# Layer 0 rows interleaved and loaded at once, and full tiles of the upper layers in plain fp32

## The chip, the cores and the metric

The kernel runs on one core of a Trainium2 chip. The metric is the device time of one execution in microseconds (us). The core has five engines with their own instruction streams, which wait for each other through semaphores: TensorE (PE: matmuls; its weight loads are shown apart as PEld), VectorE (DVE), ScalarE (ACT), GpSimd (POOL) and SyncE (SP, which here only issues DMAs). All DMAs share 16 DMA engines.

## The reference

Thirty-nine embedding rows of 16 numbers are gathered for each of 1024 samples; then come three layers of a compressed interaction network, each a contraction over all pairs of an input field h and a field k of the layer before, and a small multilayer perceptron (MLP).

```python
e = jnp.stack([tbl_0[ids[:, 0]], ..., tbl_38[ids[:, 38]]], axis=1)      # 1024 x 39 x 16, fp32
...
x0 = xk = e
for idx, (W, b) in enumerate([(w0, b0), (w1, b1), (w2, b2)]):           # W: 39 x fk x 128
    z = jax.nn.relu(jnp.einsum('bhd,bkd,hks->bsd', x0, xk, W) + b[None, :, None])
    if idx != 2:
        xk = z[:, :64, :]
        direct.append(z[:, 64:, :])
    else:
        direct.append(z)
h = jnp.concatenate([jnp.sum(jnp.concatenate(direct, axis=1), axis=-1), dense_ctx], axis=1)
h = jnp.maximum(h @ W_top1 + b_top1, 0.0)
h = jnp.maximum(h @ W_top2 + b_top2, 0.0)
y = h @ W_top3
```

## The kernel before

The batch is cut into 32 steps of 32 samples, so that a step has N = 512 columns (32 samples by 16 dimensions). For a step i the kernel does this:

- **Gather and store.** POOL gathers the rows (L301), and SP writes them to a scratch tensor in DRAM, x0_scratch[i], with one row of 512 columns for each field, and the first fields once more behind the last (`store`, L230 to L237), so that any run of consecutive fields can be read, around the end too.
- **Layer 0** uses that the contraction is symmetric: only 20 shifts between h and k are needed. `load_shifts` (L239 to L248) loads x0_shift, 117 partitions (3 slots of 39 fields) by 7 tiles, and x0_rep, the unshifted fields repeated in the 3 slots. Each of the three slots has its own two DMAs; a slot has 7 consecutive shifts, the last one 6. POOL multiplies the two (`products0`, L304), and PE contracts the 7 tiles (`layer0`, L321) in plain fp32.
- **Layers 1 and 2** use x0_pair, 128 partitions by 20 tiles: in each tile two fields of x0, each broadcast over 64 partitions. It is loaded from x0_scratch in 5 parts of 4 tiles (`load_pairs`, L250), has two buffers (even and odd steps), and is used by layer 1 of step i and then by layer 2 of step i. DVE multiplies a part with the rectified output of the layer below, which ACT has put twice into a PSUM tile (`products`, L561; prod is a ring of 8 groups of 2 tiles). PE contracts the 10 groups of a layer (`layer`, L340).

There are two kinds of group. In a **plain** group (0, 2, 4, 6, 8) PE multiplies the fp32 product with fp32 weights, two PE instructions for each tile in the trace (L351). In a **split** group (1, 3, 5, 7) ACT rounds the product to fp32r (`round_high`, L453), DVE subtracts that from the product (`low_parts`, L585), and PE does three fp32r matmuls for each tile: high by high weights, high by low weights, low by high weights (L358, L359, L363). The last group, 9 (TAIL), has one plain tile (L367) and one half tile, which is split in a way of its own (L370, L372). On DVE the low parts of a part stand behind the products of the **next** part.

The order of work is written out by hand on every engine. In a slot k, PE does layer 0 of step k, layer 2 of step k-2, layer 1 of step k; DVE does the products of layer 2 of k-2 and of layer 1 of k. SP issues, in this order, the store of step k+1, parts 0 and 1 of the pairs of step k, the shifts of step k+1, and parts 2, 3 and 4 of the pairs of step k. Of these, a part of the pairs waits until DVE has made the layer 2 products of step k-2 from the same buffer (L252), and the shifts wait until PE has used the layer 0 tiles of step k (s_used0, L242), since x0_shift has one buffer.

## Time and profile before

| | before |
|---|---|
| median of 3 runs, lowest, highest | 1501.34, 1498.09, 1523.99 us |
| the profiled execution | 1505.35 us |
| its span, first to last instruction | 1503.3 us |
| busy: PE, DVE, POOL, ACT | 87%, 75%, 46%, 32% |
| DMA traffic | 234.59 MB, 156 GB/s over the span |
| mean granted TensorE clock | 0.944 of full |

Times of the trace are counted from the span's start. A busy share is an average over the whole span; what sets the length of a step is read from the waits inside one.

### The profile page before, as it was taken

What the parts mean: (1) busy time and instruction counts of PE and PEld (TensorE: products, weight loads), DVE (VectorE), ACT (ScalarE), POOL (GpSimd) and SP (SyncE); (2) the same over time, 40 slices, a digit from 0 to 9 for tenths busy, and PEclk for the clock granted to TensorE, in tenths of its full rate; (3) what the DMA queues carried; (4) which work ended last, traced back from release to release, by engine and by line L of the source; (5) the groups of instructions that cost most, each with busy time, mean ns of one, the idle gap of its engine ahead of it and who ended that gap; (6) DMA issues with size and microseconds to landing.
All of it is one profiled execution on the core that took longest, in us unless ns stands there. A gap on an engine that the chain in (4) does not pass through costs nothing.

```text
span 1503.3 us, 11041 instructions
## 1 busy us (share of the span) xinstructions
PE 1310.0 (87%) x3640; PEld 704.5 (47%) x3640; DVE 1131.9 (75%) x740; ACT 480.3 (32%) x578; POOL 695.0 (46%) x567
## 2 busy tenths in 40 slices
PE   0768988889988988999988899988889989889979
PEld 0334444444544444554444455544445544445546
DVE  1565877777887877788876778877778888778983
ACT  1122332233332333333332333322333333233434
POOL 6607466544455644445654444555444455522000
PEclk9979999999999999999999999999999999999989
DMA  6988777788777778877777977777787777777510
GB/s 152 184 192 169 155 161 156 142 183 176 155 157 156 166 146 188 168 152 169 166 161 140 189 169 157 165 156 150 159 190 177 154 165 166 158 160 159 136 37 1
DMA packets 65859, 234.59 MB, mean 156 GB/s; under 512 B 23706, under 2 KB 34735, under 8 KB 45674
## 3 DMA queue, kind: packets, MB, share of 16 engines
q1 hardware_dynamic: 53034, 231.19, 69.6%
q0 software_dynamic: 11264, 2.70, 2.6%
q8 instruction: 29, 0.48, 0.2%
q10 hardware_dynamic: 1504, 0.01, 0.1%
q14 instruction: 28, 0.23, 0.1%
HBM read 229.97 MB, written 3.81 MB: 156 GB/s over the span
## 4 chain that ended last, share of the span: by engine, by line
DMA 37%; PE 34%; DVE 15%; SPq 8%; issue 4%; POOL 2%; DVEq 0%; ACT 0%
DMA x_pair<-x_scratch 34%; PE z_ps L351 13%; DVE prod L570 9%; PE z_ps L327 8%; DVE low L585 5%; PE z_ps L363 4%; SPq L254 3%; PE z_ps L358 2%; PE z_ps L359 2%; SPq L248 2%; SPq L246 2%; DMA x_scratch<-emb 2%; POOL emb L301 2%; PE z_ps L367 1%; SPq L235 1%
## 5 line engine op out<-in xcount | busy, mean ns | idle before, releaser
L570 DVE TENSOR_TENSOR prod<-x_pair,x_dup 128x2048 f32<-128x2048 f32 x320 | 730.1, 2282 | 295.5 <-DMA x_pair<-x_scratch 244.0
L351 PE MATMUL z_ps<-prod,w_p 128*128 128x512 f32 x1280 | 641.7, 626 | 17.3 <-ACT direct L477 9.2
L309 POOL TENSOR_TENSOR x_shift<-x_shift,x_rep 117x512 f32<-117x512 f32 (+1 forms) x210 | 289.6, 1415 | 578.1 <-DMA x_rep<-x_scratch 578.1
L453 ACT CAST high<-prod 128x1024 fp32r<-128x1024 f32 x256 | 267.9, 1046 | 769.7 <-DVE prod L570 765.2
L301 POOL DMA_INDIRECT emb<-tables,idx x352 | 404.4, 1149 | 103.9 <-issue 103.6
L351 PEld LDWEIGHTS z_ps<-prod,w_p 128*128 128x128 f32 x1280 | 254.6, 199 | 225.4 <-issue 186.3
L585 DVE TENSOR_TENSOR low<-prod,high 128x1024 fp32r<-128x1024 f32 x256 | 329.0, 1285 | 0.0
L358 PE MATMUL z_ps<-high,w_hi 128*128 128x512 f32 x512 | 317.1, 619 | 0.0
L363 PE MATMUL z_ps<-low,w_hi 128*128 128x512 f32 x512 | 172.4, 419 | 116.6 <-DVE low L585 116.5
L327 PE MATMUL z_ps<-x_shift,w 117*128 117x512 f32 (+1 forms) x448 | 205.3, 610 | 57.1 <-DVE x_shift L558 51.3
L359 PE MATMUL z_ps<-high,w_lo 128*128 128x512 f32 x512 | 205.2, 401 | 0.0
L363 PEld LDWEIGHTS z_ps<-low,w_hi 128*128 128x128 f32 x512 | 97.1, 198 | 154.8 <-DVE low L585 134.9
L327 PEld LDWEIGHTS z_ps<-x_shift,w 117*128 117x128 f32 (+1 forms) x448 | 87.1, 196 | 156.1 <-issue 148.1
L358 PEld LDWEIGHTS z_ps<-high,w_hi 128*128 128x128 f32 x512 | 101.6, 198 | 79.5 <-issue 61.0
L359 PEld LDWEIGHTS z_ps<-high,w_lo 128*128 128x128 f32 x512 | 100.0, 195 | 78.1 <-issue 66.5
L451 ACT CAST high<-prod 64x512 fp32r<-64x512 f32 x64 | 39.7, 620 | 133.5 <-DVE prod L570 122.0
L466 ACT ACTIVATE x_dup<-z_ps,bias 64x512 f32<-64x512 f32 x64 | 41.5, 648 | 84.0 <-PE z_ps L327 82.8
L367 PE MATMUL z_ps<-prod,w_p 128*128 128x512 f32 x128 | 65.4, 592 | 0.0
L582 DVE TENSOR_TENSOR high<-prod,high 64x512 fp32r<-64x512 f32 x64 | 43.8, 685 | 2.0
L470 ACT ACTIVATE direct<-z_ps,bias 64x512 f32<-64x512 f32 x64 | 43.9, 685 | 1.6
L467 ACT ACTIVATE x_dup<-z_ps,bias 64x512 f32<-64x512 f32 x64 | 41.7, 652 | 0.8
L367 PEld LDWEIGHTS z_ps<-prod,w_p 128*128 128x128 f32 x128 | 24.3, 190 | 30.6 <-issue 29.4
(55 smaller groups left out, 271.7 us busy)
## 6 DMA issues: line engine op xcount, KB each, us to landing
x_pair<-x_scratch SPq DMA_DIRECT2D x128, 512.0 KB, 13.2
x_pair<-x_scratch SPq DMA_DIRECT2D x256, 256.0 KB, 14.6
x_shift<-x_scratch SPq DMA_DIRECT2D x64, 546.0 KB
x_shift<-x_scratch SPq DMA_DIRECT2D x32, 468.0 KB
x_pair<-x_scratch SPq DMA_DIRECT2D x32, 384.0 KB, 19.3
x_pair<-x_scratch SPq DMA_DIRECT2D x64, 192.0 KB, 19.9
x_rep<-x_scratch SPq DMA_DIRECT2D x96, 78.0 KB
emb<-tables,idx POOLq DMA_INDIRECT x352, 4.2
```

The source lines that it names most:

```text
L254: sp.dma_start(to, of).then_inc(s_pair[i % 2][part], 16)
L301: pool.indirect_dma_start(emb[:, i % EB, g * D:(g + 1) * D], None, table[:, :], bass.IndirectOffsetOnAxis(ap=idx[:, at:at + 1], axis=0)).t ...
L309: nc.gpsimd.tensor_tensor(x0_shift[0:n, t, :], x0_shift[0:n, t, :], x0_rep[0:n, :], ALU.mult).then_inc(s_prod0, 1)
L327: last = nc.tensor.matmul(z_ps[0][:, :], w_0[0:n, t, :], x0_shift[0:n, t, :], start=(t == 0), stop=(t == TILES0 - 1))
L351: last = nc.tensor.matmul(z, w_p[:, w, PLAIN_TILES.index(GT * g + t), :], prod[:, slot, t, :], start=(g == 0 and t == 0), stop=False)
L358: nc.tensor.matmul(z, w_hi[:, w, at, :], high[:, k % HRING, t, :], start=False, stop=False)
L359: nc.tensor.matmul(z, w_lo[:, w, at, :], high[:, k % HRING, t, :], start=False, stop=False)
L363: last = nc.tensor.matmul(z, w_hi[:, w, at, :], low[:, slot, t, :], start=False, stop=False)
L367: nc.tensor.matmul(z, w_p[:, w, NP - 1, :], prod[:, slot, 0, :], start=False, stop=False)
L453: nc.scalar.copy(high[:, k % HRING, :, :], prod[:, slot, :, :]).then_inc(s_hi, 1)
L570: nc.vector.tensor_tensor(ring[:, slot:slot + PT, :], x0_pair[:, i % 2, PT * part:PT * (part + 1), :], x_dup[l][:, :].unsqueeze(1).to_broa ...
L585: nc.vector.tensor_tensor(low[:, slot, :, :], prod[:, slot, :, :], high[:, k % HRING, :, :].bitcast(FP32), ALU.subtract).then_inc(s_lo, 1)
```

## The change

The row of layer 0 for field h in slot j moves from partition 39*j + h to partition 3*h + j. With that order one DMA with three dimensions on its DRAM side fills all of x0_shift, and one fills x0_rep, where three of each did so before. The last slot now has 7 shifts as well (the 21st has zero weights), so all 7 tiles have 117 rows, and x0_scratch has one row more. In layers 1 and 2 the groups 1, 3, 5 and 7 become plain ones; only the half tile stays split. Their split weights, the ACT rounding and the DVE subtraction of these groups are gone.

```diff
-LAST0 = (SHIFTS - SLOTS * (TILES0 - 1)) * F
-ROWS_X = F + SHIFTS - 1
+ROWS_X = F + SLOTS * TILES0 - 1
...
-SPLIT = (1, 3, 5, 7, TAIL)
+SPLIT = (TAIL,)
...
             for l in range(2):
-                sp.dma_start(stage_s[:, l, :, :], ws[l]).then_inc(s_wraw, 16)
                 sp.dma_start(stage_t[:, l, :], wtail[l]).then_inc(s_wraw, 16)
...
                 if i > 0:
                     sp.wait_ge(s_used0, i)
-                for j in range(SLOTS):
-                    tiles = min(TILES0, SHIFTS - j * TILES0)
-                    at = x0_dram[i, j * TILES0, :]
-                    sp.dma_start(x0_shift[j * F:(j + 1) * F, 0:tiles, :],
-                                 bass.AP(at.tensor, at.offset, [[N, F], [1, tiles * N]])).then_inc(s_shift, 16)
-                    sp.dma_start(x0_rep[j * F:(j + 1) * F, :], x0_dram[i, 0:F, :]).then_inc(s_shift, 16)
+                at = x0_dram[i, 0, :]
+                sp.dma_start(x0_shift[:, :, :], bass.AP(at.tensor, at.offset, [[N, F], [TILES0 * N, SLOTS], [1, TILES0 * N]])
+                             ).then_inc(s_shift, 16)
+                sp.dma_start(x0_rep[:, :], bass.AP(at.tensor, at.offset, [[N, F], [0, SLOTS], [1, N]])).then_inc(s_shift, 16)
...
                 for t in range(TILES0):
-                    n = rows0(t)
                     pe.wait_ge(s_prod0, TILES0 * i + t + 1)
-                    last = nc.tensor.matmul(z_ps[0][:, :], w_0[0:n, t, :], x0_shift[0:n, t, :],
+                    last = nc.tensor.matmul(z_ps[0][:, :], w_0[:, t, :], x0_shift[:, t, :],
                                             start=(t == 0), stop=(t == TILES0 - 1))
...
-                    elif g != TAIL:
-                        k = split_number(l, i, g)
-                        pe.wait_ge(s_hi, k + 1)
-                        for t in range(GT):
-                            at = SPLIT_TILES.index(GT * g + t)
-                            nc.tensor.matmul(z, w_hi[:, w, at, :], high[:, k % HRING, t, :], start=False, stop=False)
-                            nc.tensor.matmul(z, w_lo[:, w, at, :], high[:, k % HRING, t, :], start=False, stop=False)
-                        pe.wait_ge(s_lo, k + 1)
-                        for t in range(GT):
-                            at = SPLIT_TILES.index(GT * g + t)
-                            last = nc.tensor.matmul(z, w_hi[:, w, at, :], low[:, slot, t, :], start=False, stop=False)
...
-                if g == TAIL:
-                    nc.scalar.copy(high[0:HALF, k % HRING, 0, :], prod[0:HALF, slot, 1, :]).then_inc(s_hi, 1)
-                else:
-                    nc.scalar.copy(high[:, k % HRING, :, :], prod[:, slot, :, :]).then_inc(s_hi, 1)
+                nc.scalar.copy(high[0:HALF, k % HRING, 0, :], prod[0:HALF, slot, 1, :]).then_inc(s_hi, 1)
...
-            act.wait_ge(s_wraw, 64)
-            nc.scalar.copy(w_hi[:, :, :, :], stage_s).then_inc(s_whi, 1)
+            act.wait_ge(s_wraw, 32)
...
-                    if g == TAIL:
-                        nc.vector.tensor_tensor(high[HALF:S, k % HRING, 0, :], prod[0:HALF, slot, 1, :],
-                                                high[0:HALF, k % HRING, 0, :].bitcast(FP32), ALU.subtract).then_inc(s_lo, 1)
-                    else:
-                        nc.vector.tensor_tensor(low[:, slot, :, :], prod[:, slot, :, :],
-                                                high[:, k % HRING, :, :].bitcast(FP32), ALU.subtract).then_inc(s_lo, 1)
+                    nc.vector.tensor_tensor(high[HALF:S, k % HRING, 0, :], prod[0:HALF, slot, 1, :],
+                                            high[0:HALF, k % HRING, 0, :].bitcast(FP32), ALU.subtract).then_inc(s_lo, 1)
...
-        slot, t = divmod(shift, TILES0)
+        j, t = divmod(shift, TILES0)
         k = (h + shift) % F
-        w0_hk[slot * F:(slot + 1) * F, t] = w0[h, k]
+        w0_hk[j::SLOTS, t] = w0[h, k]
```

The first place where the order changes is DVE in the steady part of the program, from part 2 of layer 1 of a step to the first product of layer 2 of the step before it in the other buffer. x1_dup and x2_dup are the rectified outputs of the layers below; a product waits for its part of the pairs (pairs_loaded) and for a free place in the ring (products_used). Before:

```order
L570 TENSOR_TENSOR prod<-x0_pair,x1_dup 128x2048 [waits pairs_loaded_even_2,products_used]
L585 TENSOR_TENSOR low_49<-prod,high 128x1024 [waits high_ready]
L570 TENSOR_TENSOR prod<-x0_pair,x1_dup 128x2048 [waits pairs_loaded_even_3,products_used]
L585 TENSOR_TENSOR low_49<-prod,high 128x1024 [waits high_ready]
L570 TENSOR_TENSOR prod<-x0_pair,x1_dup 128x2048 [waits pairs_loaded_even_4,products_used]
L585 TENSOR_TENSOR low_49<-prod,high 128x1024 [waits high_ready]
L596 TENSOR_REDUCE logit2<-direct2 128x32 [waits direct2_ready]
L570 TENSOR_TENSOR prod<-x0_pair,x2_dup 128x2048 [waits x2_ready,products_used]
```

The same place in the changed program (in the odd buffer):

```order
L539 TENSOR_TENSOR prod<-x0_pair,x1_dup 128x2048 [waits pairs_loaded_odd_2,products_used]
L539 TENSOR_TENSOR prod<-x0_pair,x1_dup 128x2048 [waits pairs_loaded_odd_3,products_used]
L539 TENSOR_TENSOR prod<-x0_pair,x1_dup 128x2048 [waits pairs_loaded_odd_4,products_used]
L561 TENSOR_REDUCE logit2<-direct2 128x32 [waits direct2_ready]
L539 TENSOR_TENSOR prod<-x0_pair,x2_dup 128x2048 [waits x2_ready,products_used]
```

The three subtractions between the products are gone; the order of the products is the old one.

The second place is SP in the steady part: the loads of the shifts of a step (x0_shift, x0_rep) and the first two DMAs of part 2 of the pairs behind them. Before:

```order
L246 DMA x0_shift<-x0_scratch 39x3584 [waits layer0_products_used,x0_stored_3]
L248 DMA x0_rep<-x0_scratch 39x512
L246 DMA x0_shift<-x0_scratch 39x3584
L248 DMA x0_rep<-x0_scratch 39x512
L246 DMA x0_shift<-x0_scratch 39x3072
L248 DMA x0_rep<-x0_scratch 39x512
L254 DMA x0_pair<-x0_scratch 64x2048 [waits products_ready]
L254 DMA x0_pair<-x0_scratch 32x2048 x2
```

The same place now:

```order
L242 DMA x0_pair<-x0_scratch 64x2048 [waits products_ready]
L242 DMA x0_pair<-x0_scratch 32x2048 x2
L234 DMA x0_shift<-x0_scratch 117x1x3584 [waits layer0_products_used,x0_stored_0]
L236 DMA x0_rep<-x0_scratch 117x1x512
L242 DMA x0_pair<-x0_scratch 64x2048 [waits products_ready]
L242 DMA x0_pair<-x0_scratch 32x2048 x2
```

Six DMAs have become two, behind the same waits and in the same place between parts 1 and 2 of the pairs.

The third place is PE in the steady part: layer 0 of a step and the start of the layer behind it. Before:

```order
L327 MATMUL z_ps<-x_shift,w 128x512 x7
L351 MATMUL z_ps<-prod,w_p 128x512 x2
L358 MATMUL z_ps<-high,w_hi 128x512
L359 MATMUL z_ps<-high,w_lo 128x512
L358 MATMUL z_ps<-high,w_hi 128x512
L359 MATMUL z_ps<-high,w_lo 128x512
L363 MATMUL z_ps<-low,w_hi 128x512 x2
L351 MATMUL z_ps<-prod,w_p 128x512 x2
```

Now, up to the end of that layer (18 plain tiles, then the last group):

```order
L313 MATMUL z_ps<-x_shift,w 128x512 x7
L337 MATMUL z_ps<-prod,w_p 128x512 x18
L342 MATMUL z_ps<-prod,w_p 128x512
L345 MATMUL z_ps<-high,wt_lo 128x512
L347 MATMUL z_ps<-high,wt_hi 128x512
```

The six fp32r matmuls of each split group have become two fp32 matmuls, and PE no longer waits for high or low parts inside a layer, except in its last group.

## Rows read from the trace of the kernel before

**Rows 1.** The page: engine totals, and the chain that ended last by engine.

```profile
PE 1310.0 (87%) x3640; PEld 704.5 (47%) x3640; DVE 1131.9 (75%) x740; ACT 480.3 (32%) x578; POOL 695.0 (46%) x567
...
DMA 37%; PE 34%; DVE 15%; SPq 8%; issue 4%; POOL 2%; DVEq 0%; ACT 0%
```

**Rows 2.** Timeline of PE, layer 0 of steps 3 and 31 (start, length, instruction).

```profile
165.25 6.17 PE L327 MATMUL z_ps<-x_shift,w 117*128 117x512 f32 x14
...
1391.08 6.17 PE L327 MATMUL z_ps<-x_shift,w 117*128 117x512 f32 x14
```

**Rows 3.** Timeline of PE in one step; the idle time before in brackets.

```profile
610.00 6.17 PE L327 MATMUL z_ps<-x_shift,w 117*128 117x512 f32 x14
616.01 1.88 PE L351 MATMUL z_ps<-prod,w_p 128*128 128x512 f32 x4
...
619.11 1.88 PE L351 MATMUL z_ps<-prod,w_p 128*128 128x512 f32 x4
...
631.85 1.88 PE L351 MATMUL z_ps<-prod,w_p 128*128 128x512 f32 x4
...
641.48 1.22 PE L363 MATMUL z_ps<-low,w_hi 128*128 128x512 f32 x2 [3.73 <-DVE low L585]
...
654.49 6.17 PE L327 MATMUL z_ps<-x_shift,w 117*128 117x512 f32 x14
```

**Rows 4.** Timeline of DVE in the same step, from part 2 of layer 1.

```profile
637.95 2.29 DVE L570 TENSOR_TENSOR prod<-x_pair,x_dup 128x2048 f32<-128x2048 f32 x1 [8.60 <-DMA x_pair<-x_scratch]
640.15 1.27 DVE L585 TENSOR_TENSOR low<-prod,high 128x1024 fp32r<-128x1024 f32 x1
642.36 2.29 DVE L570 TENSOR_TENSOR prod<-x_pair,x_dup 128x2048 f32<-128x2048 f32 x1 [0.94 <-DMA x_pair<-x_scratch]
...
645.70 2.28 DVE L570 TENSOR_TENSOR prod<-x_pair,x_dup 128x2048 f32<-128x2048 f32 x1
...
649.03 0.68 DVE L596 TENSOR_REDUCE logit<-direct 128x32 f32<-128x512 f32 x1
649.63 2.28 DVE L570 TENSOR_TENSOR prod<-x_pair,x_dup 128x2048 f32<-128x2048 f32 x1
```

**Rows 5.** Timeline of SP's queue around that step (DMA issues).

```profile
606.71 4.62 SPq L254 DMA_DIRECT2D x_pair<-x_scratch  x6
616.25 0.30 SPq L246 DMA_DIRECT2D x_shift<-x_scratch  x1
...
618.69 5.45 SPq L254 DMA_DIRECT2D x_pair<-x_scratch  x10
...
651.94 4.62 SPq L254 DMA_DIRECT2D x_pair<-x_scratch  x6
```

**Rows 6.** Stretches: length, busy time of five engines, then PEclk, DMA share, GB/s.

```profile
608.00:616.00 8.00, 8.00 (x20) 3.37 (x19) 8.00 (x6) 2.09 (x2) 6.12 (x6) 1.00 0.98 247
618.00:632.00 14.00, 14.00 (x45) 8.13 (x44) 9.84 (x7) 5.98 (x8) 0.00 (x0) 1.00 1.00 182
...
642.00:644.00 2.00, 2.00 (x4) 1.01 (x3) 1.64 (x1) 0.00 (x0) 1.59 (x2) 0.50 0.32 92
644.00:652.00 8.00, 8.00 (x22) 4.65 (x21) 7.97 (x7) 2.41 (x4) 6.40 (x6) 0.79 0.06 6
```

**Rows 7.** Timeline of POOL, the layer 0 products of that step.

```profile
632.91 9.64 POOL L309 TENSOR_TENSOR x_shift<-x_shift,x_rep 117x512 f32<-117x512 f32 x7 [17.27 <-DMA x_rep<-x_scratch]
```

**Rows 8.** SP's issue of part 0, DVE's start of part 2: slowest and fastest step.

```profile
779.55 4.62 SPq L254 DMA_DIRECT2D x_pair<-x_scratch  x6
...
812.30 2.29 DVE L570 TENSOR_TENSOR prod<-x_pair,x_dup 128x2048 f32<-128x2048 f32 x1 [11.13 <-DMA x_pair<-x_scratch]
...
1134.23 4.62 SPq L254 DMA_DIRECT2D x_pair<-x_scratch  x6
...
1161.87 2.29 DVE L570 TENSOR_TENSOR prod<-x_pair,x_dup 128x2048 f32<-128x2048 f32 x1 [6.53 <-DMA x_pair<-x_scratch]
```

**Rows 9.** Timeline of PE, start of the last layer 2.

```profile
1453.99 3.78 PE L351 MATMUL z_ps<-prod,w_p 128*128 128x512 f32 x4 [9.24 <-ACT direct L477]
```

More of the change, by code:

```diff
@@ L36 @@
 TAIL = NG - 1
-SPLIT = (1, 3, 5, 7, TAIL)
+SPLIT = (TAIL,)
 NS = len(SPLIT)
 PLAIN_TILES = [t for g in range(NG) if g not in SPLIT for t in (2 * g, 2 * g + 1)] + [TILES - 2]
-SPLIT_TILES = [t for g in SPLIT if g != TAIL for t in (2 * g, 2 * g + 1)]
-NP, NSP = len(PLAIN_TILES), len(SPLIT_TILES)
+NP = len(PLAIN_TILES)
 RING = 8
@@ L56 @@
 CHUNKS = B // CHUNK
-def rows0(t):
-    return LAST0 if t == TILES0 - 1 else ROWS0
 SLOTS_ALL = STEPS + 2
@@ L83, in group_of_split, with build @@
     return NG * (n // NS) + SPLIT[n % NS]
-def build(nc, dense, ids, base, table, w0a, w0b, wp, ws, wtail, biases, wt1, bt1, wt2, bt2, wt3, ident, out):
+def build(nc, dense, ids, base, table, w0a, w0b, wp, wtail, biases, wt1, bt1, wt2, bt2, wt3, ident, out):
     def sb(name, shape, dt=FP32):
@@ L112, in build @@
     w_p = sb("w_p", [S, 2, NP, S])
-    w_hi = sb("w_hi", [S, 2, NSP, S], FP32R)
-    w_lo = sb("w_lo", [S, 2, NSP, S], FP32R)
     wt_hi = sb("wt_hi", [S, 2, S], FP32R)
@@ L124, in build @@
     stage_0 = ring_flat[0:ROWS0, 0:TILES0 * S].rearrange("p (t s) -> p t s", s=S)
-    stage_s = ring_flat[:, TILES0 * S:(TILES0 + 2 * NSP) * S].rearrange("p (l t s) -> p l t s", l=2, s=S)
-    stage_t = ring_flat[0:HALF, (TILES0 + 2 * NSP) * S:(TILES0 + 2 * NSP + 2) * S].rearrange("p (l s) -> p l s", s=S)
+    stage_t = ring_flat[0:HALF, TILES0 * S:(TILES0 + 2) * S].rearrange("p (l s) -> p l s", s=S)
     pair_parts = nc.alloc_sbuf_tensor_at("pair_parts", [S, 2, TILES, N], FP32R, offset=pair_ptr)
@@ L305, in products0 @@
                 if t0 == 0:
-                    pool.wait_ge(s_shift, 2 * SLOTS * 16 * (i + 1))
+                    pool.wait_ge(s_shift, 32 * (i + 1))
                 for t in range(t0, t1):
-                    n = rows0(t)
-                    nc.gpsimd.tensor_tensor(x0_shift[0:n, t, :], x0_shift[0:n, t, :], x0_rep[0:n, :],
+                    nc.gpsimd.tensor_tensor(x0_shift[:, t, :], x0_shift[:, t, :], x0_rep[:, :],
                                             ALU.mult).then_inc(s_prod0, 1)
@@ L324, in layer0 @@
                 for t in range(TILES0):
-                    n = rows0(t)
                     pe.wait_ge(s_prod0, TILES0 * i + t + 1)
-                    last = nc.tensor.matmul(z_ps[0][:, :], w_0[0:n, t, :], x0_shift[0:n, t, :],
+                    last = nc.tensor.matmul(z_ps[0][:, :], w_0[:, t, :], x0_shift[:, t, :],
                                             start=(t == 0), stop=(t == TILES0 - 1))
@@ L379, in _ @@
             pe.wait_ge(s_wp, 32)
-            pe.wait_ge(s_whi, 2)
+            pe.wait_ge(s_whi, 1)
             pe.wait_ge(s_wlo, 1)
@@ L545, in _ @@
             nc.vector.tensor_tensor(w_0[:, :, :], w_0[:, :, :], stage_0, ALU.add).then_inc(s_w0sum, 1)
-            dve.wait_ge(s_whi, 2)
-            nc.vector.tensor_tensor(w_lo[:, :, :, :], stage_s, w_hi[:, :, :, :].bitcast(FP32), ALU.subtract)
+            dve.wait_ge(s_whi, 1)
             nc.vector.tensor_tensor(wt_lo[:, :, :], stage_t, wt_hi[0:HALF, :, :].bitcast(FP32),
@@ L554, in products0 @@
             def products0(i):
-                dve.wait_ge(s_shift, 2 * SLOTS * 16 * (i + 1))
+                dve.wait_ge(s_shift, 32 * (i + 1))
                 for t in range(TILES0):
-                    n = rows0(t)
-                    nc.vector.tensor_tensor(x0_shift[0:n, t, :], x0_shift[0:n, t, :], x0_rep[0:n, :],
+                    nc.vector.tensor_tensor(x0_shift[:, t, :], x0_shift[:, t, :], x0_rep[:, :],
                                             ALU.mult).then_inc(s_prod0, 1)
@@ L673 @@
     for shift in range(SHIFTS):
-        slot, t = divmod(shift, TILES0)
+        j, t = divmod(shift, TILES0)
         k = (h + shift) % F
-        w0_hk[slot * F:(slot + 1) * F, t] = w0[h, k]
+        w0_hk[j::SLOTS, t] = w0[h, k]
         if shift:
-            w0_kh[slot * F:(slot + 1) * F, t] = w0[k, h]
+            w0_kh[j::SLOTS, t] = w0[k, h]
     p = np.arange(S)
@@ L694 @@
             [given(f"w{l + 1}_plain", by_tile(w, PLAIN_TILES)) for l, w in enumerate(tops)],
-            [given(f"w{l + 1}_split", by_tile(w, SPLIT_TILES)) for l, w in enumerate(tops)],
             [given(f"w{l + 1}_tail", np.asarray(w)[TILES - 1]) for l, w in enumerate(tops)],
```

## The prediction

> **What bounds the kernel now.** I read the page first: PE is busy 87% of the span, yet the chain that ended last lies more on DMA than on PE [rows 1]. So PE looks full on average, and something else decides at some point of each step. The timeline of PE gives the step: layer 0 of step 3 starts at 165.25 and that of step 31 at 1391.08, 28 steps later [rows 2], which is 43.78 us a step. Nearly all of the time is made of these steps, so I price one and multiply.
>
> Next the timeline of PE inside a step [rows 3]. Layer 0 takes 610.00 to 616.01, 6.01 us. Layer 2 behind it runs without a wait to 631.85, 15.84 us. Layer 1 would take as long, so a step without any wait is 6.01 + 2 x 15.84 = 37.7 us. The other 6 us are one wait per step and its consequence: PE stands for 3.73 us before the low parts of group 3 of layer 1 [rows 3], and the granted clock is then 0.50 of full, 1.2 instead of 2.4 GHz, for a few us [rows 6].
>
> Who is late there is read on DVE [rows 4]: it waited 8.60 us for part 2 of the pairs, until 637.95, and the low parts PE needs stand behind that product, at 640.15. Part 2 was issued at 618.69, behind the six shift loads that began at 616.25 [rows 5], just when PE had finished layer 0. So the wait ends on a DMA, and there are two ways back from it. One is E to L: PE ends layer 0 (E), SP issues the shifts and part 2, part 2 lands (L). The other is the buffer's: DVE finishes a part, the layer 2 products release the buffer, and SP issues parts 0 and 1 of the next step.
>
> The stretches tell which is tighter [rows 6]. From 608 to 632 the DMA engines are full (share 0.98 and 1.00), at 247 GB/s while parts 0 and 1 move and 182 GB/s while the shifts and part 2 do. From 644 to 652 they do nothing (0.06), until SP issues part 0 at 651.94, directly after the product that ends at 649.63 + 2.28 = 651.91 [rows 4, 5]. Thus the **transfer loop**: from L (637.95) DVE needs 13.99 us until the next part 0 can be issued, and from that issue the DMA engines work through parts 0 and 1, the shifts and part 2 until the next L. The step less the first is 43.78 - 13.99 = 29.8 us for the second, on average. Single steps have 27.64 (1134.23 to 1161.87) to 32.75 (779.55 to 812.30) [rows 8].
>
> **PE's work grows.** A plain and a split group together take 619.11 - 616.01 = 3.10 us [rows 3]. A plain tile costs as much as a layer 0 tile, two instructions of 6.01/14 = 0.429 us, so two plain groups take 4 x 0.859 = 3.43 us. Four pairs a layer: 4 x 0.33 = 1.33 us more, 2.7 us more a step. A step without a wait is then 6.01 + 2 x 17.17 = 40.35 us. This is the floor, at full clock.
>
> **DVE and ACT lose the split work.** Eight subtractions a step go, and ACT's roundings of the same groups. ACT is busy 32% and was not late, so that frees nothing by itself. On DVE it shortens the way from L to the next issue. Of the 13.99 us, part 2 ends at L + 2.29; part 3 waits for its load, which was there at L + 4.41 [rows 4] whatever DVE does, and ends at L + 6.7. Part 4 (the DMA engines fall silent about L + 6, [rows 6]) ends at L + 9.0, the reduction (0.6) at L + 9.6, and the releasing product at L + 11.9. So 13.99 becomes about 11.8 us, a gain of 2.2. PE also stops depending on the subtraction behind part 2: after L it needs 2.29 (product) + 5 plain groups (8.6) + the tail (0.86 + 0.86) + layer 0 (6.01) = 18.6 us until the next E, where it was 654.49 + 6.1 - 637.95 = 22.7.
>
> **The shift loads.** Six issues become two. They start 616.25 and part 2 starts 618.69 [rows 5], 0.41 us each, so part 2 is issued 1.6 us sooner after E. That counts in full only if the DMA engines would have been idle, and for nothing if they are still busy with parts 0 and 1; the rows show no pause between the two, so the bounds are 0 and 1.6. The bytes grow: before 2 x 546 + 468 + 3 x 78 = 1794 KB, now 3 x 546 + 3 x 78 = 1872 KB, 78 KB more. The shifts needed 632.91 - 616.25 = 16.7 us from issue to POOL's start [rows 5, 7], so 4% more is at most 0.7 us; I take 0.5. Whether one load of 117 rows moves faster than three of 39 no row shows; I take the old rate and leave the gain to a rival. The Trainium skill, "DMA: Bandwidth & Descriptors", section "Why a DMA increments its semaphore by 16 and not by 1", says that a load is spread on the largest number of engines up to 16 that divides the slowest dimension of both sides. By it 39 rows and 117 against 39 both use 13 engines, so the merging would bring no engine more; the sum above would stand as it is. No run here shows the number of engines.
>
> So the transfer loop becomes 11.8 + 29.8 + 0.5 = 42.1 us, or 40.5 us if the shorter issue counts in full. PE's floor is 40.35. With the step between these I take 41.1 us. The loop over E is no longer than that: 18.6 us on PE, and E to L, 637.95 - 616.1 = 21.9 us less up to 1.6, gives 38.9 to 40.5. And if PE is the bound, the ring lets DVE release part 0 after four groups of layer 1, long before E, so the transfers have slack of some 3 us against their scatter. Waits that are left are about 1 us a step.
>
> **What costs nothing.** Split weights that are no longer loaded come back as plain ones, the same bytes. The conversion of weights at the start is gone, but layer 0 of step 0 waits for its shifts there, not for weights. POOL's products take 9.64 us from 632.91 [rows 7] and end 12 us before layer 0 needs them at 654.49; this cover shrinks to some 8 us in a shorter step. If it were gone, PE would wait in layer 0 one for one.
>
> **Start and end.** Up to 165.25 the program waits for loads; fewer issues give perhaps 2 us (from 10 less, if the loads are faster, to 3 more). From 1391.08 to the end are 112.2 us: four layers more expensive by 1.33 each, 5.3 us. Against that the wait of 9.24 us before the last layer 2 [rows 9] goes: ACT did the freeing activation L477 behind the roundings of groups 1 to 7 of that very layer, which are removed. About 0.8 us stays, and the slow clock after it (3.78 instead of 1.88 us for four matmuls, and a little behind) is saved too, 2.8 us. Net 112.2 + 5.3 - 8.4 - 2.8 = 106.3.
>
> **The sum.** 163.3 + 28 x 41.1 + 106.3 = 1420.4 us span. The profiled execution has 1505.35 for a span of 1503.3, 2.05 more, and stands 4.0 above the median: 1420.4 + 2.05 - 4.0 = 1418 us. With steps of 40.35 to 42.1 it is 1397 to 1446.
>
> **Rivals.** (a) *The shift load gets faster.* The stretch with shifts moves 182 GB/s, that with pairs alone 247 [rows 6]; were the shifts to reach the latter's pace, 16.7 us would shrink by some 4 us, the transfer loop falls to 38, and PE alone is the bound: 155 + 28 x 40.35 + 106.3 - 2 = 1389 us. For it: the slots were loaded 39 neighbouring partitions at a time. Against it: share 1.00 says the engines were never idle. The Trainium skill, "SBUF — State Buffer", section "Door 1: The DMA port swizzle (why [64,N] ≈ [32,N])", says that up to 64 neighbouring partitions from 0 on reach only half of the 16 ports; by it the first old load is confined and the new one is not, and the time is the one just given.
> (b) *The transfers stretch.* With a shorter step the same bytes are moved with less idle time, while gathers and stores run beside them. At the slowest segment seen, 32.75, the loop is 11.8 + 32.75 = 44.6 us and the time 1516, no gain; it decides from a mean of 32 us on. Its middle, 31.3, gives 43.1 us and 1474. Against it: only single steps show such values.
> (c) *Slower: the single load is spread on fewer engines.* Three dimensions on one side, 117 rows on the other; if instead of 13 only 9 engines carried it, 14.7 us of transfer (16.7 less some 2 of latency) become 21.2, the step 41.1 + 6.5 = 47.6, the time 1600. It loses from 2.7 us on, at fewer than 11 engines. Nothing in the trace speaks for it.
>
> **How the numbers follow.** Forecast 0.62, (a) 0.2, (b) 0.12, (c) 0.06. The likeliest is 1418. The range runs from 1390, PE's floor with the faster start, to 1448, the transfer loop without any help; left out are a bit of (a), most of (b) and (c). A measurement of this kernel tells about 2% from no change, 1471 us. Faster by more: the forecast, (a) and half of (b), 0.88; within 2%: 0.06; slower: 0.06.
>
> **What would show it.** Right: steps of 40.3 to 42 us between the layer 0 starts, a layer of 17.2 us, a granted clock close to 1, DVE without subtractions of 128 x 1024, no wait of 9 us before the last layer. If PE stands less than 0.5 us a step, (a) holds or the issues counted. If the stretch from the issue of part 0 to part 2 has grown above 31 us, it is (b); if POOL starts more than 20 us after the issue of the shifts, (c). The prediction would be wrong if a plain tile cost more than 0.86 us, or if the freed DVE did not bring the issue of part 0 closer to L.

## The result, and the profile after

The changed kernel takes 1378.69 us (median of 4 runs, 1376.56 to 1381.87). The kernel before took 1512.43 (4 runs). The ratio is 0.918, with a 95% interval of 0.913 to 0.922; it goes by the faster executions alone, since two of the four runs of the kernel before (1523.5 and 1524.0) were slower ones, and so it is not the quotient of the two medians. The forecast was 1418, in a range of 1390 to 1448: the direction was right, and the time lies 11 us below the range. The profiled execution has 1379.45 us for a span of 1377.4.

First the page of the changed kernel: totals, the main DMA queue (packets, MB, share of 16 engines' span) and the chain that ended last.

```profile
PE 1328.3 (96%) x3128; PEld 588.1 (43%) x3128; DVE 838.3 (61%) x483; ACT 210.3 (15%) x321; POOL 621.9 (45%) x567
...
q1 hardware_dynamic: 52042, 233.81, 60.1%
...
PE 92%; DMA 4%; POOL 2%; SPq 1%; issue 1%; ACT 0%
```

The chain was spread over DMA, PE and DVE [rows 1]; now 92% of it is PE. The queue's row is worth a comparison with the same row of the page before:

```profile
q1 hardware_dynamic: 53034, 231.19, 69.6%
```

Share times span is the **packet time**, the durations of this queue's packets added up and divided by the 16 engines: 0.696 x 1503.3 = 1046 us before, 0.601 x 1377.4 = 828 us after. The bytes grew by 1%, and their packets took 21% less time. Packets can overlap on an engine (a stretch below has a share of 1.19), so the packet time also contains time in which one packet stood beside another.

Timeline of PE after: layer 0 of step 3, one step in the middle, layer 0 of step 31, and the start of the last layer 2.

```profile
141.58 1.88 PE L313 MATMUL z_ps<-x_shift,w 117*128 117x512 f32 x4
...
585.32 6.17 PE L313 MATMUL z_ps<-x_shift,w 117*128 117x512 f32 x14
591.33 15.62 PE L337 MATMUL z_ps<-prod,w_p 128*128 128x512 f32 x36
...
608.50 15.61 PE L337 MATMUL z_ps<-prod,w_p 128*128 128x512 f32 x36
...
625.66 6.17 PE L313 MATMUL z_ps<-x_shift,w 117*128 117x512 f32 x14
...
1271.10 4.46 PE L313 MATMUL z_ps<-x_shift,w 117*128 117x512 f32 x10
...
1329.54 5.85 PE L337 MATMUL z_ps<-prod,w_p 128*128 128x512 f32 x13 [0.78 <-ACT direct L449]
```

A step is 625.66 - 585.32 = 40.34 us, and so is the mean of all 28, (1271.10 - 141.58)/28. No row of PE in this step carries a wait: the 3.73 us of before [rows 3] are gone. A layer is 608.50 - 591.33 = 17.17 us. The wait before the last layer 2, 9.24 us before [rows 9], is 0.78. With 1377.4 - 1271.10 = 106.3 us of tail, the span splits like this:

| us | before | forecast | after |
|---|---|---|---|
| start, to layer 0 of step 3 | 165.25 | 163.3 | 141.58 |
| one step | 43.78 | 41.1 | 40.34 |
| 28 steps | 1225.8 | 1150.8 | 1129.5 |
| tail | 112.2 | 106.3 | 106.3 |

Of the 125.9 us that the span lost, 96.3 are in the steps, 23.7 at the start, 5.9 in the tail.

The same step on SP's queue, POOL and DVE of the changed kernel:

```profile
591.58 0.87 SPq L234 DMA_DIRECT2D x_shift<-x_scratch  x1
592.49 0.83 SPq L236 DMA_DIRECT2D x_rep<-x_scratch  x1
593.36 6.11 SPq L242 DMA_DIRECT2D x_pair<-x_scratch  x10
...
617.93 5.03 SPq L242 DMA_DIRECT2D x_pair<-x_scratch  x6
...
601.48 8.65 POOL L296 TENSOR_TENSOR x_shift<-x_shift,x_rep 117x512 f32<-117x512 f32 x7 [17.13 <-DMA x_rep<-x_scratch]
...
595.03 2.29 DVE L539 TENSOR_TENSOR prod<-x_pair,x_dup 128x2048 f32<-128x2048 f32 x1 [7.16 <-PE z_ps L337]
```

From the issue of the shifts to POOL's start it is 601.48 - 591.58 = 9.9 us, where it was 16.7 [rows 5, 7]. Parts 0 and 1 are issued at 617.93, 13.7 us ahead of the next E at 631.67; before it was 9.5 us ahead (606.71 to 616.25, [rows 5]). DVE's longest wait in the step is now for PE. Stretches of the changed kernel (columns as in [rows 6]):

```profile
594.00:596.00 2.00, 2.00 (x6) 0.86 (x5) 0.96 (x1) 0.00 (x0) 0.00 (x0) 1.00 0.88 366
...
598.00:600.00 2.00, 2.00 (x6) 0.84 (x5) 1.54 (x1) 1.96 (x3) 0.00 (x0) 1.00 1.19 290
600.00:602.00 2.00, 2.00 (x6) 0.87 (x5) 1.54 (x3) 0.02 (x1) 0.52 (x1) 1.00 0.88 284
...
628.00:630.00 2.00, 2.00 (x6) 0.81 (x5) 0.22 (x1) 0.00 (x0) 0.00 (x0) 1.00 0.00 0
```

While the shifts and the pairs behind them move, from 594 to 610, the eight stretches of 2 us have 222 to 366 GB/s, 288 on average. The like stretch of both kernels, from the issue of the shifts to POOL's start, has 181 GB/s before and 255 after:

```profile
616.20:632.90 16.70, 16.70 (x51) 9.34 (x51) 11.64 (x8) 7.73 (x10) 0.00 (x0) 1.00 0.97 181
```

```profile
591.60:601.50 9.90, 9.90 (x24) 4.37 (x23) 5.26 (x3) 4.51 (x7) 0.02 (x1) 1.00 0.80 255
```

Just before E the engines move nothing: now the transfers wait for PE. The granted clock stays at 1.00, 2.4 GHz; it was 0.50 after the wait [rows 6].

So both misses are in the transfers. The step went through the forecast's lower bound, PE's floor (predicted 40.35), and the start gained 23.7 us where 2 were forecast.

### The profile page after: what moved, and what is told of

Its sections match the earlier page's. It is cut to its first block, busy times and chain, and to the rows that moved or that the text cites. A ratio compares the mean times of both kernels' runs of the same rounds, so it can differ in the third digit from the quotient of the medians.

```text
span 1377.4 us, 9117 instructions
## 1 busy us (share of the span) xinstructions
PE 1328.3 (96%) x3128; PEld 588.1 (43%) x3128; DVE 838.3 (61%) x483; ACT 210.3 (15%) x321; POOL 621.9 (45%) x567
## 4 chain that ended last, share of the span: by engine, by line
PE 92%; DMA 4%; POOL 2%; SPq 1%; issue 1%; ACT 0%
PE z_ps L337 70%; PE z_ps L313 13%; PE z_ps L342 4%; DMA x_scratch<-emb 2%; PE z_ps L345 2%; PE z_ps L347 2%; POOL emb L289 2%; SPq L242 1%; POOL x_shift L296 1%; DMA emb<-tables,idx 1%; DMA x_rep<-x_scratch 1%; PE z_ps L368 1%; PE z_ps L369 1%; PE z_ps L370 1%; PE z_ps L405 0%
## 5 line engine op out<-in xcount | busy, mean ns | idle before, releaser
L337 PE MATMUL z_ps<-prod,w_p 128*128 128x512 f32 x2304 | 1002.9, 594 | 8.9 <-ACT direct L442 4.2
L337 PEld LDWEIGHTS z_ps<-prod,w_p 128*128 128x128 f32 x2304 | 438.5, 191 | 548.5 <-issue 535.1
L296 POOL TENSOR_TENSOR x_shift<-x_shift,x_rep 117x512 f32<-117x512 f32 x210 | 261.0, 1276 | 525.4 <-DMA x_rep<-x_scratch 525.4
L289 POOL DMA_INDIRECT emb<-tables,idx x352 | 360.0, 1023 | 103.9 <-issue 103.6
L313 PE MATMUL z_ps<-x_shift,w 117*128 117x512 f32 x448 | 202.2, 601 | 38.0 <-DVE x_shift L527 37.1
L313 PEld LDWEIGHTS z_ps<-x_shift,w 117*128 117x128 f32 x448 | 85.3, 192 | 135.7 <-issue 127.2
L342 PE MATMUL z_ps<-prod,w_p 128*128 128x512 f32 x128 | 65.4, 592 | 0.0
L449 ACT ACTIVATE direct<-z_ps,bias 128x512 f32<-128x512 f32 x32 | 22.0, 687 | 273.7 <-PE z_ps L347 273.7
L342 PEld LDWEIGHTS z_ps<-prod,w_p 128*128 128x128 f32 x128 | 24.3, 190 | 30.6 <-issue 30.6
L345 PEld LDWEIGHTS z_ps<-high,wt_lo 64*128 64x128 f32 x64 | 11.7, 183 | 48.5 <-issue 48.5
L345 PE MATMUL z_ps<-high,wt_lo 64*128 64x512 f32 x64 | 31.9, 498 | 0.0
L347 PE MATMUL z_ps<-high,wt_hi 128*128 128x512 f32 x64 | 31.8, 497 | 0.0
L561 DVE TENSOR_REDUCE logit<-direct 128x32 f32<-128x512 f32 x32 | 21.7, 679 | 4.1 <-ACT direct L449 4.1
L556 DVE TENSOR_REDUCE logit<-direct 128x32 f32<-128x512 f32 x32 | 21.7, 679 | 0.0
```

The source lines that it names most:

```text
L289: pool.indirect_dma_start(emb[:, i % EB, g * D:(g + 1) * D], None, table[:, :], bass.IndirectOffsetOnAxis(ap=idx[:, at:at + 1], axis=0)).t ...
L296: nc.gpsimd.tensor_tensor(x0_shift[:, t, :], x0_shift[:, t, :], x0_rep[:, :], ALU.mult).then_inc(s_prod0, 1)
L313: last = nc.tensor.matmul(z_ps[0][:, :], w_0[:, t, :], x0_shift[:, t, :], start=(t == 0), stop=(t == TILES0 - 1))
L337: last = nc.tensor.matmul(z, w_p[:, w, PLAIN_TILES.index(GT * g + t), :], prod[:, slot, t, :], start=(g == 0 and t == 0), stop=False)
L342: nc.tensor.matmul(z, w_p[:, w, NP - 1, :], prod[:, slot, 0, :], start=False, stop=False)
L345: nc.tensor.matmul(z, wt_lo[:, w, :], high[0:HALF, k % HRING, 0, :], start=False, stop=False)
```

## Experiments

Four explanations were on record before the first runs, P, N, S and D; the fifth, M, came after the first four of them. **P**: the place. Rows of one load now land on all 117 partitions, not on 39 neighbouring ones. **N**: the number of loads, two instead of six. **S**: the copies in DRAM have 20 rows instead of 19. **D**: the split work that is gone had disturbed the transfers. **M**: transfers are slower when shifts and pairs stand in a full queue together. (In the expectations of the section on PE's price, M stands for something else: that PE alone sets the step.) "Segment" is the issue of part 0 to the landing of part 2, worked out as in the prediction: the step less L to the next issue. It says how long the transfers take only where they, and not PE, hold the step. The kernel before has a segment of 29.8 us.

### One half of the change at a time

The new layout and single loads alone, with all split work kept (against the changed kernel; the converted weights, roundings and subtractions of before come back with it):

```diff
-SPLIT = (TAIL,)
+SPLIT = (1, 3, 5, 7, TAIL)
```

> The kernel before with only the new layer 0 layout and its two single loads; groups 1, 3, 5, 7 stay split. Theories on why the loads got faster: P, the rows of one load now land on all 117 partitions instead of 39 neighbouring ones; N, two DMAs instead of six; S, the copies of 20 rows instead of 19 into the scratch tensor no longer hold up the queue; D, the removed split work of DVE and ACT disturbed the transfers. By P, N and S the time from the issue of the shifts to POOL's start falls from 16.7 to about 10 us here too; the transfer loop is then 13.99 + 29.8 - 6.7 = 37.1 us, below a split step's work on PE of 37.7, so a step of 38 to 39 us and a total of 1310 to 1340 us, faster than the changed kernel. By D the shifts stay at 16.7 us and the total above 1470.

Measured: 1401.19 us, ratio 0.929 (0.920 to 0.939); step 40.83, start 147.46.

Plain groups alone, with the row order, the six loads and the 19-row copies of before (against the changed kernel):

```diff
-                at = x0_dram[i, 0, :]
-                sp.dma_start(x0_shift[:, :, :], bass.AP(at.tensor, at.offset, [[N, F], [TILES0 * N, SLOTS], [1, TILES0 * N]])
-                             ).then_inc(s_shift, 16)
...
+                for j in range(SLOTS):
+                    tiles = min(TILES0, SHIFTS - j * TILES0)
+                    at = x0_dram[i, j * TILES0, :]
+                    sp.dma_start(x0_shift[j * F:(j + 1) * F, 0:tiles, :],
+                                 bass.AP(at.tensor, at.offset, [[N, F], [1, tiles * N]])).then_inc(s_shift, 16)
...
```

> The changed kernel with the old layer 0 layout, the old six loads and the copies of 19 rows: only the plain groups are new. By P, N and S the shifts still need 16.7 us, the transfer loop is 11.8 + 29.8 = 41.6 us, and the total is about 1435 us (165 + 28 x 41.6 + 106). By D the shifts need 10 us and the total is 1380 to 1400.

Measured: 1412.76 us, ratio 0.938 (0.928 to 0.948); step 41.34, start 161.97, tail 106.3, shifts 16.7 us on average. The five runs reach from 1408 to 1428, and the profiled one is the longest. The total lies 22 us below what P, N and S gave (1435) and above D's range; the shifts decide, and they are as slow as before. It is near the forecast's own sum, 163.3 + 28 x 41.1 + 106.3, though that also counted on fewer issues, which this kernel does not have. Its L to part 0 in the timeline of DVE and SP:

```profile
602.58 2.29 DVE L546 TENSOR_TENSOR prod<-x_pair,x_dup 128x2048 f32<-128x2048 f32 x1 [7.51 <-DMA x_pair<-x_scratch]
...
613.78 4.62 SPq L249 DMA_DIRECT2D x_pair<-x_scratch  x6
...
642.16 2.29 DVE L546 TENSOR_TENSOR prod<-x_pair,x_dup 128x2048 f32<-128x2048 f32 x1 [6.76 <-DMA x_pair<-x_scratch]
...
654.37 4.62 SPq L249 DMA_DIRECT2D x_pair<-x_scratch  x6
```

11.20 and 12.21 us, where the forecast said 11.8, and 41.34 - 11.7 = 29.6 us for the segment, where it kept 29.8. (69% of this kernel's chain lies on PE, so part of its steps may be held by the floor.) D falls as the only cause: without split work the old loads are as slow as ever.

The first kernel's rows, the same two engines:

```profile
600.24 4.62 SPq L251 DMA_DIRECT2D x_pair<-x_scratch  x6
...
608.37 0.87 SPq L243 DMA_DIRECT2D x_shift<-x_scratch  x1
...
627.66 2.29 DVE L567 TENSOR_TENSOR prod<-x_pair,x_dup 128x2048 f32<-128x2048 f32 x1 [6.32 <-DMA x_pair<-x_scratch]
...
641.54 4.62 SPq L251 DMA_DIRECT2D x_pair<-x_scratch  x6
```

L to part 0 is 13.88 us as before (13.99), so the segment is 40.83 - 13.88 = 26.95 us: the new loads take 2.9 us out of it. I had expected more (a step of 38 to 39), since I put the whole saving of the shift load on the loop; but its shifts take 14.5 us on average here and not 10. They are issued 8.1 us after part 0, and parts 0 and 1 still move then: with SP waiting for them (below), it is 12.3 us on average from the issue of part 0 to that of the shifts.

The two halves close the account: with 11.7 us and 26.95 us the loop is 38.7, below PE's 40.34, and then PE alone sets the step. The changed kernel itself cannot show the 38.7, since its transfers wait for PE.

### What about the loads is faster

20-row copies in the kernel before:

```diff
-ROWS_X = F + SHIFTS - 1
+ROWS_X = F + SHIFTS
```

> The kernel before with one edit: the copy of the first fields behind the last has 20 rows instead of 19 (the 20th is never read). By S this alone frees the queue: SP's stores no longer take up to 8 us, the shifts fall towards 10 us and the total to 1310 to 1400. By P, N and D the total stays within 1% of the kernel before, about 1500.

1510.67 us, ratio 1.003 (0.999 to 1.008). S falls.

The kernel before with interleaved rows (the weights' rows follow), but still three loads of 39 rows and three of the copies, each to every third partition:

```diff
-                    sp.dma_start(x0_shift[j * F:(j + 1) * F, 0:tiles, :],
-                                 bass.AP(at.tensor, at.offset, [[N, F], [1, tiles * N]])).then_inc(s_shift, 16)
-                    sp.dma_start(x0_rep[j * F:(j + 1) * F, :], x0_dram[i, 0:F, :]).then_inc(s_shift, 16)
+                    sp.dma_start(x0_shift[j:ROWS0:SLOTS, :, :],
+                                 bass.AP(at.tensor, at.offset, [[N, F], [1, TILES0 * N]])).then_inc(s_shift, 16)
+                    sp.dma_start(x0_rep[j:ROWS0:SLOTS, :], x0_dram[i, 0:F, :]).then_inc(s_shift, 16)
```

> The kernel before with the interleaved rows, but still three loads of 39 rows for x0_shift and three for x0_rep, each landing on every third partition; SP issues six DMAs as before, from the same DRAM rows as before. By P it is as fast as the single loads on the same split groups, shifts about 10 us and a total of 1310 to 1345. By N nothing is gained: shifts 16 to 17 us, a total of 1480 to 1510. By S part of the gain is there (its copies have 20 rows).

1409.82 us, ratio 0.937 (0.926 to 0.947); step 40.74, start 156.2, segment 40.74 - 13.89 = 26.85. The time is 65 us above what P expected (the same too large credit as above), but against the rival it decides: the same six loads, of the same rows of DRAM plus the padding, give nearly all of the gain that the two single loads gave in that kernel, by their partitions alone.

The rows in the order of before and all split work, with one load whose outermost dimension is the slot (against the kernel with the new loads and all split work; the load of the copies and the weights' rows follow):

```diff
-[[N, F], [TILES0 * N, SLOTS], [1, TILES0 * N]]
+[[TILES0 * N, SLOTS], [N, F], [1, TILES0 * N]]
```

> The kernel before with its own row order (slot by slot, partition 39j+h) but one load each for x0_shift and x0_rep, with the slot as the outermost dimension on the DRAM side. If only the number of loads mattered, the first shift load, which finds the queue empty, takes 9 to 10 us to the first product (14.0 before, 8.7 in the changed kernel). 
One run: 2039.1 us, step 60.5. Its first load, on SP and DVE:

```profile
25.55 0.83 SPq L243 DMA_DIRECT2D x_shift<-x_scratch  x1
...
67.55 4.30 DVE L555 TENSOR_TENSOR x_shift<-x_shift,x_rep 117x512 f32<-117x512 f32 x7 [48.43 <-DMA x_rep<-x_scratch]
```

42.0 us from issue to use, while the first load of the changed kernel takes this:

```profile
24.91 0.94 SPq L234 DMA_DIRECT2D x_shift<-x_scratch  x1
...
35.27 4.31 DVE L527 TENSOR_TENSOR x_shift<-x_shift,x_rep 117x512 f32<-117x512 f32 x7 [24.15 <-DMA x_rep<-x_scratch]
```

10.4 us; the kernel before needs 41.85 - 26.62 = 15.2 there, the strided one 12.3. So one load in place of six is no gain by itself, and with the other order of dimensions and of rows it takes four times as long. The DMA queue of this kernel has a packet time of 0.423 x 2037.0 = 862 us, hardly more than the changed kernel's 828, while the program is 660 us longer: the engines stand idle, which fits a load that few of them carry. The packet records of the traces (start, duration and size of each DMA packet) show how many. The rows of x0_shift move in packets of 14336 bytes (before, those of the last slot in 12288). In the first load three of them are under way at once for 28.7 of 31.6 us here, and never more than four; in the changed kernel it is 13 for 4.4 of 5.9 us, and in the kernel before 13 for 6.4 of 12.1 us. The Trainium skill, "DMA: Bandwidth & Descriptors", section "Why a DMA increments its semaphore by 16 and not by 1", says that the number of engines is the largest up to 16 that divides the slowest dimension of both sides. By that rule, as an estimate, it is 3 here and 13 in the changed kernel. The packets agree, with 3 and 13 at once. So three engines are the cause here, while the kernel before had the same 13 as the changed one and was slow for another reason.

The strided loads once more, now in the changed kernel with its plain groups:

```diff
-                at = x0_dram[i, 0, :]
...
+                for j in range(SLOTS):
+                    at = x0_dram[i, j * TILES0, :]
+                    sp.dma_start(x0_shift[j:ROWS0:SLOTS, :, :],
...
```

> The changed kernel with six strided loads (three of 39 rows to every third partition, three of the copies) in place of the two. If the place of the rows is the cause and their number only matters at the start: the transfer loop is 11.8 + 26.9 (the segment of the strided loads with all split work in place) = 38.7 us, below PE's 40.34, so steps of 40.34; start 150 (156.2 less the 6 us that plain groups saved there with single loads); tail 106.3; 1386 to 1390 us. Rival N (two loads instead of six matter in every step): steps of 40.8 or more, above 1400.

1391.3 us, ratio 0.919 (0.914 to 0.924); step 40.34, start 149.0, tail 106.3. In a step held by PE, N does not show, and with all split work it does not either (40.74 and 40.83); it shows at the start: 149.0 instead of 141.6. Six strided issues hold SP for 5.35 us (614.25 to 619.60 in the kernel before with strided loads), two single ones for 1.78.

The packet time sorts these kernels within each kind of groups; beside it stands the mean duration of a packet of 14336 bytes, from the packet records of the whole program:

| loads of the shifts | packet time, us | one packet of 14336 bytes, us |
|---|---|---|
| six, neighbouring rows (before; 20-row copies; plain groups alone) | 1046; 1035; 1035 | 1.21; 1.19; 1.17 |
| six, every third partition (split kept; plain groups) | 945; 904 | 0.85; 0.70 |
| two, interleaved (split kept; changed kernel, two profiles) | 931; 828, 824 | 0.83; 0.60, 0.60 |

In the first load, those that end before any packet of the pairs begins take 1.09 us in the kernel before, 0.73 in the strided one and 0.60 in the changed one.

### Full queue or empty

Parts 0 and 1 held back until PE has finished layer 0, so that nothing is loaded ahead of E (against the changed kernel):

```diff
+                if k + 1 < STEPS:
+                    sp.wait_ge(s_used0, k + 1)
                 load_pairs(k, 0)
```

> The changed kernel with one more wait on SP: parts 0 and 1 of the pairs wait for the end of layer 0 of their step, like the shifts, so that parts 0 and 1, shifts and part 2 stand in the queue together and nothing is moved ahead. Theory M: the transfers are slower (215 to 240 GB/s) when shifts and pairs are mixed in a full queue, as in the shift-only kernel, than when the queue was drained before (about 280 as in the changed kernel); part 2 then lands 24 us after the end of layer 0, PE waits, and a step has 18.6 + 24.5 = 43 us, a total near 1450. Theory D: it is the split work on DVE and ACT that slows transfers; then the rate stays at 280 GB/s, part 2 lands 20 us after the end of layer 0, and the step stays at 40.3 us, the total at 1380 to 1390.

1502.11 us, ratio 0.994 (0.990 to 0.998); step 43.75 in the profiled execution, with 1481 us the shortest of ten (up to 1513). SP, POOL and DVE in one step:

```profile
594.49 3.22 SPq L242 DMA_DIRECT2D x_pair<-x_scratch  x6
597.81 0.87 SPq L234 DMA_DIRECT2D x_shift<-x_scratch  x1
...
613.82 8.60 POOL L298 TENSOR_TENSOR x_shift<-x_shift,x_rep 117x512 f32<-117x512 f32 x7 [21.23 <-DMA x_rep<-x_scratch]
...
617.62 2.29 DVE L541 TENSOR_TENSOR prod<-x_pair,x_dup 128x2048 f32<-128x2048 f32 x1 [10.34 <-DMA x_pair<-x_scratch]
```

Nearly the whole gain is gone with the split work still absent. The shifts wait 16.0 us here, behind parts 0 and 1. By the landing of part 2, 24.0 us after E on average, M's 24 is met and not D's 20, while the total lies some 50 us above M's 1450. But the rate is neither M's 215 to 240 GB/s nor D's 280. From the issue of the shifts to POOL's start it is no lower than the 255 of the changed kernel:

```profile
597.80:613.80 16.00, 16.00 (x39) 7.06 (x38) 7.54 (x4) 3.29 (x5) 0.00 (x0) 1.00 1.02 262
```

The packet time is 883 us, against 828. So most of the loss is the place in the queue and not a slower rate.

The opposite: the kernel with the new loads and all split work, its shifts held back until parts 0 and 1 have landed:

```diff
+                sp.wait_ge(*pairs_loaded(k, 1))
```

> The shift-only kernel (split groups as before) with one more wait on SP: the shifts are issued only when parts 0 and 1 of the pairs have landed, so that the shift load finds an empty queue. By M the time from the issue of the shifts to POOL's start falls from 14.5 to about 10 us with all the split work in place, and the total stays within 2% of the shift-only kernel's 1401 us or below it. By D it stays at 13 us or more and the total grows by some 2 us a step, to 1430 to 1460.

1394.57 us, ratio 0.924 (0.917 to 0.930), against 1401.19 without the wait: the intervals overlap, so the time tells nothing apart. The shifts take 10.2 us instead of 14.5, with all split work in place, which is D's end; and the packet time falls from 931 to 856 us. Some of M may be true, then, but the 4.3 us of a shift were standing behind bytes already queued: with the wait SP issues the shifts 4.6 us after E, and from E to POOL's start it is 14.8 us, without it 14.6. What holds its step at 40.37 us is seen on PE as waits for the subtractions; these stand behind products of DVE, which waits for the pairs, and the chain that ended last lies on DMA and DVE:

```profile
DMA 37%; DVE 27%; PE 17%; SPq 9%; issue 7%; POOL 3%; DVEq 0%; ACT 0%
...
L568 DVE TENSOR_TENSOR prod<-x_pair,x_dup 128x2048 f32<-128x2048 f32 x320 | 729.8, 2281 | 191.5 <-DMA x_pair<-x_scratch 154.9
```

```profile
L361 PE MATMUL z_ps<-low,w_hi 128*128 128x512 f32 x512 | 169.9, 413 | 53.1 <-DVE low L583 52.9
```

So it is still the transfer loop that sets the step here: 13.8 us from L to the issue of part 0, and 26.6 from there to L.

### Once the loads are fast, PE's price decides

If PE alone sets the step, a split group, which is cheaper on PE (0.33 us for a pair of groups), should pay again wherever nothing waits for its subtraction. Group 1 of both layers split:

```diff
-SPLIT = (TAIL,)
+SPLIT = (1, TAIL)
```

> The changed kernel with group 1 of both upper layers split again (its converted weights and subtractions too). Theory M (once the shift load is fast, PE alone sets the step, so its own price decides): the floor falls by 2 x 0.33 to 39.67 us, steps of 39.7, start 142 to 147, tail 106: 1360 to 1367 us. Rival T (the transfer loop is right behind PE, so a cheaper PE only waits more): steps stay at 40.2 to 40.8, 1375 to 1400.

1358.37 us, ratio 0.900 (0.895 to 0.904); step 39.68.

Group 1 of layer 1 and all four of layer 2, whose parts are loaded long before:

```diff
-SPLIT = (TAIL,)
+SPLITS = {1: (1, TAIL), 2: (1, 3, 5, 7, TAIL)}
```

> The changed kernel with all four groups of layer 2 split again and group 1 of layer 1. Theory M: the floor falls by 5 x 0.33 to 38.67 us, start 142 to 147, tail 108 to 112 (ACT's roundings stand ahead of the freeing activation of the last layer 2 again): 1335 to 1345. Rival T: the transfer loop takes over, steps of 39.7 or more, 1365 to 1400.

1338.3 us, ratio 0.886 (0.882 to 0.890); step 38.70, start 142.8, tail 109.9. Two layer 0 starts of neighbouring steps, then the stretch of its 28 steps:

```profile
607.22 6.17 PE L329 MATMUL z_ps<-x_shift,w 117*128 117x512 f32 x14
...
645.92 4.46 PE L329 MATMUL z_ps<-x_shift,w 117*128 117x512 f32 x10
```

```profile
143.00:1226.00 1083.00, 1083.00 (x2911) 545.42 (x2910) 873.40 (x535) 312.00 (x393) 578.46 (x487) 1.00 0.69 188
```

PE is busy in all 1083 us at a granted clock of 1.00.

The same with SP's wait for parts 0 and 1:

> As the kernel split by layer, and SP also waits for parts 0 and 1 to land before it issues the shift loads. If the mixed queue costs as much here as with all split work in place, shifts take 10 instead of 13 to 15 us from issue to use and the step is up to 0.5 us shorter than without the wait; under theory M alone the step is PE's floor, 38.7, in both and the wait changes nothing (within 0.5%).

1337.79 us, ratio 0.886 (0.882 to 0.891), step 38.70: the wait changes nothing, as it must where PE is the bound. This kernel differs from the one with the same wait and all groups split (1394.57) in groups 3, 5 and 7 of layer 1 alone. Without their subtractions it is 12.1 us from L to the next issue instead of 13.8, on average, and the segment is the same 26.5 us. So the loop is 38.6 us instead of 40.4, just below PE's floor of 38.7, and 91% of the chain lies on PE instead of 17%. And the changed kernel once more beside these:

> The changed kernel itself once more, on the same chip as the three beside it: 1375 to 1385, steps of 40.34.

1379.69 us, ratio 0.915 (0.910 to 0.919), step 40.34. The kernel split by layer is 3.0% below it.

## Why the prediction was wrong

**The step that failed** is this one: "Whether one load of 117 rows moves faster than three of 39 no row shows; I take the old rate and leave the gain to a rival". The transfer loop was then 11.8 + 29.8 + 0.5 = 42.1 us, above PE's floor. The last two terms together are 26.95 us with the new loads, so the loop is 38.7 and lies below the floor. That is 28 x 0.76 = 21.3 us of the 43.0 us between the forecast's span and the measured one. The other 21.7 us are the start, forecast at 2 us less and measured at 23.7: the first three steps wait for their shift loads in a row (layer 0 starts at 36.11, 69.14 and 99.03 instead of 42.69, 82.36 and 119.91), so a faster load counts there 6.6 to 7.7 us at each of them. "10 less, if the loads are faster" was too small a bound even for the rival. With plain groups alone the start is 3.3 us shorter; that this is near the forecast's 2 is luck, since these were to come from fewer issues, and this kernel has six as before.

**The rival was right.** (a) said that the loop falls to about 38 us and PE alone is the bound, at 40.35 us a step; the two halves give 38.7, and 40.34 was measured. Its time, 1389, is 10 us too long, because its start of 155 was 141.6. It had a chance of 0.20 on the argument that the share of 1.00 [rows 6] showed engines that were never idle. That argument is the lesson. A share of 1.00 says that packets are under way, not how fast they go: at the first load, before any matmul and before the first packet of the pairs, the engines of the kernel before are as busy as those of the changed one and move half as much. Stretches before, with strided loads (split work kept), and after:

```profile
27.50:31.00 3.50, 0.00 (x0) 0.00 (x0) 0.00 (x0) 0.00 (x0) 2.59 (x4) 1.00 0.89 164
```

```profile
27.70:33.30 5.60, 0.00 (x0) 0.00 (x0) 0.00 (x0) 0.00 (x0) 4.22 (x5) 1.00 0.76 231
```

```profile
26.60:30.00 3.40, 0.00 (x0) 0.00 (x0) 0.00 (x0) 0.00 (x0) 2.48 (x4) 1.00 0.86 329
```

The row that spoke for the rival, 182 against 247 GB/s at a full share, was in the trace of before and was quoted; I read it as a mix of loads, not as a defect of one.

**The cause of the rate** is shown as far as the partitions: the same six loads, spread over all partitions, take the packet time from 1046 to 945 us, and with plain groups from 1035 to 904. The Trainium skill, "SBUF — State Buffer", section "Door 1: The DMA port swizzle (why [64,N] ≈ [32,N])", says that up to 64 neighbouring partitions from 0 on reach only half of the 16 ports. The strided loads agree with it: 0.73 us for a packet of the first load instead of 1.09, with 13 the commonest number under way at once in both. That it is the ports no run shows by itself. The rest, from 904 to 828 with two loads instead of six, is measured and not explained. Nor is all of the fall from 1046 to 828 the loads' own: with two loads in both kernels it is still 931 with all split work, and 856 once the shifts find an empty queue, as they do behind PE in the changed kernel.

**What held.** A pair of plain groups by 3.43 us and a layer by 17.17: exact. The floor 40.35: 40.34. L to part 0 from 13.99 to 11.8: 11.2 and 12.2 with plain groups alone. The tail 106.3: exact, with the wait before the last layer 2 from 9.24 to 0.78 us. The forecast that keeps the old rate, 1418, is near the time of the kernel that keeps the old loads, 1413, in part by luck, since it also counted on fewer issues. Rivals (b) and (c) did not occur; (c) exists, though, in the kernel with the slot outermost, and cost more than I gave it, since 3 engines carried the load and not 9.

**What it comes down to.** The two halves do not add up: alone they have ratios of 0.929 and 0.938, whose product is 0.871, and together 0.918. The plain groups shorten the loop by 2.2 us, but they raise PE's floor from 37.7 to 40.34, and with the fast loads this floor is what one pays. The kernel split by layer gives part of it back. What made all splits together slow is the split of groups 3, 5 and 7 of layer 1, which lengthens the way from L to the next issue by 1.7 us. Whether it is their place behind part 2 or only their number was not separated.

## What to carry to other kernels

A DMA share of 1.00 is no proof that transfers run at their best: compare GB/s of neighbouring stretches, and packet time (share times span) for the same bytes. When a loop of waits is shortened, work out the next bound with the old price and the new one; the side that a rival stands on may be read from a row that is already quoted. After a bound has moved from transfers to PE, choices made to relieve the transfers or DVE should be priced again.

## What was not expected of the hardware

- Three loads of 39 rows to neighbouring partitions cost more packet time than three to every third partition: 1046 against 945 us in a whole program, from the same rows of DRAM.
- The order of dimensions in one load of 117 rows: 10.4 us from issue to use with 39 outermost, 42.0 with 3 outermost.
- Shift loads that are queued while pair loads move: packet time of 931 us, against 856 when they wait for these to land. From E to POOL's start the two are equal (14.6 and 14.8 us), so the wait neither gains nor loses there.
- The number of packets under way at once tells the number of engines that carry a load: 3 with the slot outermost, 13 with 39 outermost.
